# Two of four state additions directly behind the mix on VectorE, output heads 4 to 7 ahead of the state wait on TensorE, and the order copies of the input from ScalarE to GpSimd

### Which function is being tuned?

```python
def _mamba(u, Wi, cw, Alog, dtb, Dp, nw, Wo):
    zxbcdt = u @ Wi                        # 256 z, 384 xBC, 8 dt
    xBC = causal depthwise conv of 4 taps, then silu
    dt = softplus(dt + dtb)
    dA = exp(dt * -exp(Alog))
    def step(h, inp):                      # 8 heads x 32 x 64 state
        h = dA_t[:, :, None, None] * h + (dt_t[:, :, None] * x_t)[..., None] * B_t[:, None, None, :]
        y = einsum('bhdn,bn->bhd', h, C_t)
    y = (y + Dp * xh) * silu(z)
    y = y * rsqrt(mean(y * y) + 1e-5) * nw
    return y @ Wo

for i in range(4):
    y = _mamba(seq[PERMS[i]], ...)         # then back to pixel order
    branches.append(y)
return x + fused + gelu(groupnorm(proj(concat(branches))))
```

### What was edited?

VectorE: `carry_state` for chunks 1 and 2 is issued directly behind their own mix, ahead of the edge joining and the third tap; before, it was the first thing of the next slot. Chunks 0 and 3 stay as they were. TensorE: the output matmuls of heads 4 to 7 come first and wait for the mix alone; the wait for the state stands ahead of head 0. The state matmul's PSUM region shares its bank with heads 0 to 3. The 12 order copies of an image move from ScalarE's slot 1 to the end of GpSimd's slot 3.

```diff
--- before.py
+++ after.py
@@ -675,10 +675,11 @@
         def chunk_out(pe, b, t, c, odd):
 
             mm = nc.tensor
-            pe.wait_ge(S["s_upd"], chunk_no(b, t, c) + 1)
             pe.wait_ge(S["m_ready"], chunk_no(b, t, c) + 1)
-            for h in range(HEADS):
+            for h in (4, 5, 6, 7, 0, 1, 2, 3):
                 q = h % 4
+                if h == 0:
+                    pe.wait_ge(S["s_upd"], chunk_no(b, t, c) + 1)
                 mm.matmul(ps[32 * q:32 * q + 32, 512 * (B_Y + h // 4):512 * (B_Y + h // 4) + CHUNK],
                           buf(xbg, c, 448)[:, HEAD * h:HEAD * h + HEAD], mix[:, c % 2, h, :],
                           start=True, stop=True)
@@ -821,8 +822,6 @@
                     skip_term(act, b, t, odd)
                     square(act, b, t - 1, 1 - odd)
                     first_tap(act, b, t + 1, 2)
-                    if PERM_FROM <= t < PERM_FROM + PERMS:
-                        permute(act, t - PERM_FROM)
                 if c == 2:
                     silu_tile(act, b, t + 1, 1 - odd)
                 if c == 3:
@@ -834,16 +833,6 @@
 
             act.activation(local[:, 1024 * n:1024 * n + 1024].rearrange("p (h w) -> p h w", w=64),
                            inner[:, 16 * n:16 * n + 16, :], ACT.Copy, scale=lw[:, 4:5]).then_inc(S["local_init"], 1)
-
-        def permute(act, n):
-
-            if n < 4:
-                pick, dst = ordered(1)[0]
-            else:
-                pick, dst = (ordered(2) + ordered(3))[(n - 4) // 2]
-                n %= 2
-            rows = slice(16 * n, 16 * n + 16)
-            act.activation(dst[:, rows, :], pick(inner)[:, rows, :], ACT.Copy).then_inc(S["perm_done"], 1)
 
         def skip_term(act, b, t, odd):
 
@@ -1056,7 +1045,8 @@
                 nc.vector.memset(convs[:, :, :, TILE:], 0.0).then_inc(S["edge_clear"], 1)
             for c in range(CPT):
                 tb, cb = lagged(t, c, 1)
-                carry_state(dve, b, tb, cb)
+                if c < 2:
+                    carry_state(dve, b, tb, cb)
                 if c == 1:
                     scale_out(dve, b, t - 2)
                 if c < XBLK:
@@ -1067,6 +1057,8 @@
                 y_carried(dve, b, tb, cb)
                 y_sum(dve, b, tb, cb)
                 mix_chunk(dve, b, t, c)
+                if c in (1, 2):
+                    carry_state(dve, b, t, c)
                 if c == 2:
                     join_edges(dve, b, t + 1)
                 if c < XBLK:
@@ -1334,6 +1326,16 @@
                 nc.gpsimd.tensor_copy(seq[:, 0, 1024 * n:1024 * n + 1024].rearrange("p (h w) -> p h w", w=64),
                                       inner[:, 16 * n:16 * n + 16, :])
 
+        def permute(n):
+
+            if n < 4:
+                pick, dst = ordered(1)[0]
+            else:
+                pick, dst = (ordered(2) + ordered(3))[(n - 4) // 2]
+                n %= 2
+            rows = slice(16 * n, 16 * n + 16)
+            nc.gpsimd.tensor_copy(dst[:, rows, :], pick(inner)[:, rows, :]).then_inc(S["perm_done"], 1)
+
         def pool_body(pool, b, t, odd):
             g = nc.gpsimd
             for c in range(CPT):
@@ -1369,6 +1371,9 @@
                     n = tile_no(b, t - 1)
                     pool.wait_ge(S["sq_ready"], n + 1)
                     g.tensor_tensor(ssum, ssum, sq[:, TILE:2 * TILE], ALU.add).then_inc(S["ssum_ready"], 1)
+                if c == 3 and PERM_FROM <= t < PERM_FROM + PERMS:
+                    settle(pool)
+                    permute(t - PERM_FROM)
                 if c == 3 and POS_FROM <= t < POS_FROM + POS_PIECES:
                     add_position(pool, b + 1, t - POS_FROM)
```

### What did one profiled run look like?

How to read it: one execution, slowest core, us unless ns; L and a number is a source line. 1 busy time by engine, 2 the same in 40 slices (tenths; PEclk the granted TensorE clock), 3 DMA queues, 4 the chain that set the end, 5 groups by cost and what they waited for, 6 DMA issues and landing times. The chain is left out here.

```text
span 6411.0 us, 130647 instructions
## 1 busy us (share of the span) xinstructions
PE 5390.8 (84%) x37772; PEld 2673.3 (42%) x37772; DVE 4972.9 (78%) x8167; ACT 4624.6 (72%) x6259; POOL 3689.7 (58%) x5632
## 2 busy tenths in 40 slices
PE   3888878888788887888878888788887888878887
PEld 1444434444344443444434444344443444334443
DVE  3887768876788767887678876788767887678876
ACT  2887748877488765887658885688756877478784
POOL 3666626666366654666546665466744666446664
PEclk8999989999899998999989999899998999989998
DMA  1112111121111111121111211112111121111211
GB/s 50 39 38 51 32 58 35 39 51 39 52 38 37 48 41 51 38 50 37 39 50 38 51 36 40 49 39 50 35 51 41 38 50 36 46 44 37 52 35 57
DMA packets 265920, 278.52 MB, mean 43 GB/s; under 512 B 78470, under 2 KB 230838, under 8 KB 264118
## 3 DMA queue, kind: packets, MB, share of 16 engines
q1 hardware_dynamic: 265142, 269.45, 15.3%
HBM read 199.51 MB, written 36.18 MB: 37 GB/s over the span
## 5 line engine op out<-in xcount | busy, mean ns | idle before, releaser
L1162 DVE SCALAR_TENSOR_TENSOR arena<-ps,taps,arena 128x512 f32<-128x512 f32 x2304 | 1720.3, 747 | 107.8 <-ACT arena L897 52.6
L1110 DVE SCALAR_TENSOR_TENSOR arena<-ps,gm 128x1024 f32<-128x1024 f32 x1024 | 1247.6, 1218 | 325.1 <-ACT ps L819 304.0
L1357 POOL TENSOR_TENSOR gm<-xbg,const 128x128 f32<-128x128 f32 x1024 | 468.4, 457 | 1387.9 <-ACT xbg L813 1387.3
L682 PE MATMUL ps<-arena,xbg 128*32 128x128 f32 x16384 | 688.6, 288 | 537.5 <-DVE st L1100 510.9
L1348 POOL TENSOR_TENSOR ygt<-ygt,y 128x256 f32<-128x256 f32 x1024 | 746.4, 729 | 683.8 <-DVE y L1131 675.0
L819 ACT ACTIVATE ps<-ps 128x1024 f32<-128x1024 f32 x1024 | 1038.1, 1014 | 89.6 <-PE ps L662 89.0
L813 ACT ACTIVATE xbg<-ps 128x448 f32<-128x448 f32 x1024 | 556.3, 543 | 624.8 <-PE ps L651 610.8
L1350 POOL TENSOR_TENSOR ygt<-ygt,gate 128x256 f32<-128x256 f32 x1024 | 873.5, 853 | 80.3
L682 PEld LDWEIGHTS ps<-arena,xbg 128*32 128x32 f32 x16384 | 398.4, 112 | 843.9 <-DVE st L1100 842.2
L897 ACT ACTIVATE arena<-ps,taps 128x512 f32<-128x512 f32 x768 | 519.4, 676 | 278.7 <-PE ps L629 278.3
L1360 POOL TENSOR_TENSOR xw<-xbg,wtab 128x256 f32<-128x256 f32 x1024 | 631.9, 617 | 0.0
(11 more groups left out here) (161 smaller groups left out, 10217.2 us busy)
## 6 DMA issues: line engine op xcount, KB each, us to landing
ecs<-ecs_d SPq DMA_DIRECT2D x2056, 64.0 KB, 2.3
csr<-cs_d SPq DMA_DIRECT2D x2056, 3.0 KB
c_low<-xs SPq DMA_DIRECT2D x256, 128.0 KB, 2.2
xp<-in_x_dram SPq DMA_DIRECT2D x9, 2048.0 KB, 13.1
arena<-in_x_dram SPq DMA_DIRECT2D x8, 2048.0 KB, 7.5
out_dram<-arena SPq DMA_DIRECT2D x32, 512.0 KB, 2.8
csl<-cb_d SPq DMA_DIRECT2D x514, 12.0 KB
ecs_d<-xs SPq DMA_DIRECT2D x9, 512.0 KB, 2.6
```

What stands on the lines that cost most here:

```text
L682: mm.matmul(ps[32 * q:32 * q + 32, 512 * (B_Y + h // 4):512 * (B_Y + h // 4) + CHUNK], buf(xbg, c, 448)[:, HEAD * h:HEAD * h + HEAD], mix[ ...
L1110: nc.vector.scalar_tensor_tensor(mix[:, c % 2], decay.rearrange("p (h t) -> p h t", h=HEADS), HUGE, buf(gm, c, CHUNK).unsqueeze(1).broadca ...
L1162: nc.vector.scalar_tensor_tensor(acc, bank(B_X[j]), tap_weight(i, j, k), acc, ALU.mult, ALU.add)\
```

### How long did it take before?

| | |
|---|---|
| time, median of 3 runs | 6398.82 us (6380.56 to 6424.08) |
| profiled execution | 6413.12 us, span 6411.0 us |
| mean granted TensorE clock | 0.932 |
| busy: PE, DVE, ACT, POOL | 5390.8, 4972.9, 4624.6, 3689.7 us |
| PE L682 (first output matmul) idle for DVE L1100 (state addition) | 510.9 us, 630 times |
| DVE L1100 idle for PE L671 (state matmul) | 276.1 us, 190 times |
| ACT L813 idle for PE L651 | 610.8 us |

### What happened to the run time?

The edit hardly moved the run time (+0.42%).

The changed kernel takes 6427.6 us, median of 8 runs (6418.95 to 6437.69), against 6401.46 us before (8 runs, 6380.56 to 6424.08). The ratio is 1.0042, 95% interval [1.0024, 1.0060]: a little slower, where about 6220 us had been forecast.

A forecast was written before the change was run, and what follows sets the result against it. The prediction saw a ring through four engines, none full over a tile, as the bound. From 6399 us it took 130 for the additions and 50 for the copies: about 6220 us, 8 times in 10 between 6110 and 6350.

The forecast's parts named there:

- GpSimd has room for a copy of 1 to 2 us: In chunk 3 GpSimd waits mostly for ScalarE, so it can take an order copy of 1 to 2 us.
- The copies' price on ScalarE: ScalarE loses 96 copies, 172 us; about half a microsecond of each comes back, since ScalarE otherwise waits for edges: 50 us.
- The additions' gain: Chunk 2's state addition starts 1.5 us sooner; 0.7 us per tile, 0.35 without local taps, taken as 0.5 x 256 = 130 us.
- The arm that was named: TensorE, late from chunk 2's addition into the next tile: chunk 3's addition waits 1.07 us for it; about 0.7 us should go.
- such a short wait: At chunk 1's moved addition, VectorE may wait briefly for the state matmul; no gain there, no size given.
- worth little more: On TensorE, starting four heads ahead of the wait for the state adds little to the gain; no size given.
- ScalarE's arm: Joined edges, SiLU, table load, decay exp, mix of chunk 3; it comes about 0.3 us later behind the moved addition.
- The way to slower that was named: VectorE stalls behind both mixes, delaying ScalarE's arm 0.7 us a tile; GpSimd copies delay the next mix: about 6500 us; 0.07 for over 1% slower.

### Why was the prediction wrong?

**The main cause.** The change is a gain and a larger loss. The moved additions, with the new order of heads, gained: with the copies left on ScalarE the kernel took 6328.42 us against 6401.86. Moving the copies to the end of GpSimd's slot 3 (its work in the stretch of chunk 3) lost more: from 6328.42 to 6427.6 us, 99 us. It lost because a copy of 2.1 us there runs beside VectorE's local tap (a tap of the 3x3 convolution, 128x1024, with both large inputs in SBUF), which lies between the mix and the state addition of chunk 3, and the two don't run together: the tap took 2.52 us instead of 1.28 in 64 of 256 cases, and 1.45 us beside the short copies of 1.05 us. With the same copies in slot 1, where VectorE's operations read PSUM, the tap was back at 1.28 us and the kernel at 6307.09 us, 120 us less. With the copies kept in slot 3 and the local tap moved ahead of the mix, the tap was at 1.28 us too and the kernel at 6259.48 us (the kernel before took 6411.46 us beside it). Both ways of parting the two help, so it is the pair that costs, and not the slot.

The size of the loss depends on the rest of the kernel: with the additions at their old place the same move of the copies cost only 34 us (6435.99 against 6401.86). Why the old order suffers less was not taken apart.

**What the 120 us are made of.** The local taps together took 411.8 us against 326.7 with the copies in slot 1, 85 us more, all of it in taps behind the mix of chunk 3. At positions 1 to 13 of the 8 images (104 tiles) the stretch from that mix to the first mix of the next tile took 80 us more in total. The late tap also made TensorE wait for the addition of chunk 3, over 1.5 us in 62 of these tiles. In one tile read closely it waited 1.59 us, the granted clock over the 3.5 us from the next output projection matmuls on was 0.56, and these four matmuls took 3.39 us instead of 1.98. They took over 2.6 us in 36 of the 62 tiles, in 1 of the other 42, and in none with the copies in slot 1, where no such wait was over 0.8 us. Their mean was 2.46 us against 1.99, 49 us more, and the stretch from the mix of chunk 0 to that of chunk 1, where the next chunk's matmuls stand behind them, took 61 us more. The other stretches and tiles took some 25 us less.

**The step that failed: "GpSimd has room for a copy of 1 to 2 us".** It had the time, as the 22 us for the copies in slot 1 show, but the prediction asked only whether GpSimd was idle, and not what VectorE ran at that moment. Besides, GpSimd's idle time of chunk 3 (3.75 us waiting for ScalarE, in the tile that the prediction read) lies ahead of its work for that chunk, and the change puts the copy behind it. The kernel before showed the collision already. In this row GpSimd is the one that waits, beside a local tap that ran 1767.26 to 1768.53:

```profile
1767.41 1.72 POOL L1350 TENSOR_TENSOR ygt<-ygt,gate 128x256 f32<-128x256 f32 x1
```

The same multiplication took 0.73 us in the slots without a local tap. The Trainium skill, page "SBUF — State Buffer", section "Who interferes with whom", says that a VectorE instruction with two SBUF inputs contends with a GpSimd instruction that reads SBUF, that the port pair they share is an exclusive lock, and that the order of issue decides which of the two blocks. This case's traces agree in both directions: tap 1.28 to 2.52 us behind the copy, GpSimd 0.73 to 1.71 us behind the tap, and no VectorE operation with a PSUM operand lengthened by a copy of 2.18 us.

**The copies' price on ScalarE.** Forecast: 172 us of work, of which 50 come back. Measured: left out altogether, they give back 43 us (6328.42 to 6285.28), so that estimate was sound, as an upper bound; moved into GpSimd's slot 1 they give back 21 us. The relief itself came as forecast: in most tiles with a long copy the mix of chunk 3 came 6.72 us behind that of chunk 2 before, and 6.31 us after.

**The additions' gain was mis-sized.** Forecast 130 us (0.5 us a tile), measured 73. The arm that was named did shrink: from the mix of chunk 3 to that of the next chunk 0 it took 0.4 to 0.6 us less per tile with the additions alone. But 0.09 us a tile came back between the mix of chunk 1 and that of chunk 2, where VectorE now waits in order for the state matmul (in the median the addition starts 0.05 us behind that matmul's end, and before the change it started 0.45 us behind it; such a short wait the prediction had named), and tile 18, in which the load of the next image starts, grew from 23.28 to 25.02 us, 14 us over the 8 images. The prediction also gave the whole gain to chunk 2's addition and called the order of heads "worth little more". With chunk 2's addition alone the kernel gained 39 us; the rest, about half, comes from chunk 1's addition and the order of heads together.

**ScalarE's arm did not come 0.3 us later.** The mix of chunk 3 stood 6.31 us behind that of chunk 2 after the change as before it, in most tiles without a copy (positions 17, 19, 20 and 21 of an image, for instance). The joining of the edges, which the addition was put ahead of, got shorter by most of what the addition takes: 558 ns on average before, 383 after, 397 with the copies left on ScalarE. It too has both operands in SBUF. In the changed kernel it ran 1758.82 to 1759.20 and ended with the GpSimd operation that had begun at 1758.45:

```profile
1758.45 0.72 POOL L1352 TENSOR_TENSOR ygt<-ygt,gate 128x256 f32<-128x256 f32 x1
```

Before, the joining began earlier behind its mix and ended together with a GpSimd operation too, with this same multiplication in 128 of its 224 cases and with another operation in most of the others. So the addition filled a wait that the durations had hidden. That is read from the traces; no run was made for it alone.

**The way to slower that was named.** It had VectorE stall behind the mixes for late state matmuls, and slow GpSimd copies delay the next tile's mix. Neither is the cause: VectorE's waits for the state matmul fell from 276.1 to 223.6 us, the copies were as fast on GpSimd as on ScalarE, and the mixes' waits for GpSimd rose only from 15.7 to 31.9 us.

**The range.** 6110 to 6350 us held every kernel that had both additions moved and no copy beside the local tap (6259 to 6328 us), and missed the one that was asked for by 78 us, for the one term that had been taken as free. Its middle was too low even without that term: 6307.09 us was measured with the copies in slot 1, against 6220.

### What carries over to other kernels?

Before work is moved to GpSimd, look at what VectorE runs at that moment, not only at whether GpSimd is idle: list the VectorE operations beside the new place that have both inputs in SBUF, and take each of them as running after the moved work. An operation whose duration differs from slot to slot for the same shape (here GpSimd's 0.73 and 1.72 us) is a sign of such a collision in the trace of the kernel before. What the collision costs depends on who waits behind it: 56 taps of 1.55 us ahead of a wait stood in a kernel that was 73 us faster. Keep two-SBUF-input operations out of the stretch between a wait and the result that another engine waits for, above all where that wait can also cost TensorE its clock.

### What did the runs show of the hardware?

- VectorE's local tap (128x1024, both large inputs in SBUF) and a GpSimd copy that reads SBUF ran one after the other: 2.52 us instead of 1.28 beside a copy of 2.12 us. With one operand in PSUM, VectorE's taps, additions and mix kept their time beside a copy of 2.18 us.
- The same order copy took 2.1 us for column orders and 1.05 us for row orders, and this on both engines (ScalarE 2.15 and 1.06 us).
- A wait of 1.59 us between TensorE's two halves of a chunk's heads was followed by a granted clock of 0.56 over the next 3.5 us, and matmuls of 1.98 us took 3.39; with a wait of 0.35 us at the same place (the same tile of the same image), in the kernel with the copies in slot 1, they took 1.98. Over 104 tiles of the changed kernel, 36 of the 62 with a wait over 1.5 us had slow matmuls there, and 1 of the 42 with a wait under 0.8 us: a wait of this length went with the lower clock often, but not always.
